# Keeping the gathered sum of hop zero in its PSUM bank until the residual step

### Which function is being tuned?

```python
def _L3_gnn_ref(X, A, Wv, bv, aw, ab, Wk, bk):
    ...
    transition = alpha_matrix / (jnp.sum(alpha_matrix, axis=-1, keepdims=True) + 1e-12)
    H = jnp.zeros(X.shape[:-1] + (d,), dtype=X.dtype)
    Xk = X
    for k in range(Wk.shape[0]):
        H = H + Xk @ Wk[k] + bk[k]
        Xk = jnp.einsum('bij,bjd->bid', transition, Xk)
    return jax.nn.relu(H)
...
x = _layernorm(x + _L3_gnn_ref(x, adj, ...), axis=-1)
```

### What was edited?

The first instruction of sum_out (twice, one per graph) now writes its sum over the gathered product in PSUM, where it wrote over y_out in SBUF. The relu and residual step then reads this operand from PSUM and not from SBUF, and writes y_out as before. sum_graph, the form for the last pair, is changed in the same way. The number of instructions, the waits and the order are the same, and so is the task that hands the bank back.

```diff
             def sum_out(t):
                 dve.wait_ge(S["gather_zero"], count("gather_zero", t.pair))
                 dve.wait_ge(S["bias_zero"], t.done())
-                for b in range(PAIR):
-                    y = of(y_out, t)[:, b]
-                    last = dve.scalar_tensor_tensor(y, halves(bank_of("gather_zero", t))[:, b], row_inv[:, t.pair, b:b + 1], y, ALU.mult, ALU.add)
+                bank = bank_of("gather_zero", t)
+                for b in range(PAIR):
+                    gathered = halves(bank)[:, b]
+                    last = dve.scalar_tensor_tensor(gathered, gathered, row_inv[:, t.pair, b:b + 1], of(y_out, t)[:, b], ALU.mult, ALU.add)
                 next_step(last)
-                dve.scalar_tensor_tensor(flat(of(y_out, t)), flat(of(y_out, t)), 0.0, flat(of(x3, t)), ALU.max, ALU.add).then_inc(S["sum_out"], 1)
+                dve.scalar_tensor_tensor(flat(of(y_out, t)), bank[:, :], 0.0, flat(of(x3, t)), ALU.max, ALU.add).then_inc(S["sum_out"], 1)
 
             def sum_graph(b, task, product):
                 def go(t):
                     dve.wait_ge(S[product], count(product, t.pair))
                     dve.wait_ge(S["bias_zero"], t.done())
-                    y = of(y_out, t)[:, b]
-                    next_step(dve.scalar_tensor_tensor(y, bank_of(product, t)[:, 0:F], row_inv[:, t.pair, b:b + 1], y, ALU.mult, ALU.add))
-                    next_step(dve.scalar_tensor_tensor(y, y, 0.0, of(x3, t)[:, b], ALU.max, ALU.add))
+                    y, gathered = of(y_out, t)[:, b], bank_of(product, t)[:, 0:F]
+                    next_step(dve.scalar_tensor_tensor(gathered, gathered, row_inv[:, t.pair, b:b + 1], y, ALU.mult, ALU.add))
+                    next_step(dve.scalar_tensor_tensor(y, gathered, 0.0, of(x3, t)[:, b], ALU.max, ALU.add))
```

### What did one profiled run look like?

The page is one execution under the profiler, slowest core; times in us unless marked ns, Lnnn a source line. Parts: engine busy times, 40 slices in busy tenths (PEclk is TensorE's granted clock), DMA queues, the critical chain, the costliest instruction groups (busy, mean ns, idle before and its releaser), DMA issues.

```text
span 206.6 us, 4810 instructions; the slowest of 8 cores (206.1 to 206.6 us)
## 1 busy us (share of the span) xinstructions
PE 195.9 (95%) x1525; PEld 188.6 (91%) x1525; DVE 160.4 (78%) x527; ACT 146.4 (71%) x322; POOL 146.9 (71%) x260
## 2 busy tenths in 40 slices
PE   8899899999999999999999999999999999999940
PEld 8799899999999979999899889999999999999930
DVE  1654777686485799985999789986599995998993
ACT  5679889999983898756874874584539977757522
POOL 5396999999999988098684911287957594765783
PEclk9999999999999999999999999999999999999996
DMA  4899986567100000000000000001000023011004
GB/s 130 233 285 255 290 237 191 150 180 199 51 29 2 2 3 0 0 3 0 2 2 3 0 0 3 2 16 40 0 3 0 0 93 89 27 56 51 30 24 152
DMA packets 10261, 14.62 MB, mean 71 GB/s; under 512 B 1398, under 2 KB 5884, under 8 KB 10236
## 3 DMA queue, kind: packets, MB, share of 16 engines
q1 hardware_dynamic: 10236, 14.31, 23.7%
HBM read 12.21 MB, written 2.10 MB: 69 GB/s over the span
## 4 chain that ended last, share of the span: by engine, by line
PE 81%; DMA 5%; DVE 5%; SPq 4%; POOL 2%; issue 1%; POOLq 0%
PE bank L818 22%; PE bank L819 21%; PE bank L820 21%; DMA adj_in<-in_nodes_t 5%; PE bank L939 4%; PE bank L980 3%; PE bank L838 3%; PE bank L999 3%; SPq L614 2%; SPq L562 1%; PE bank L970 1%; PE bank L1049 1%; PE bank L848 1%; SPq L558 1%; POOL units_middle L766 1%
## 5 line engine op out<-in xcount | busy, mean ns | idle before, releaser
L818 PE MATMUL bank<-w_hi,units_split 128*128 128x256 f32 (+1 forms) x160 | 50.3, 314 | 1.6 <-DVE w_lo L1332 0.9
L819 PE MATMUL bank<-w_lo,units_split 128*128 128x256 f32 (+1 forms) x160 | 48.7, 305 | 0.0
L820 PE MATMUL bank<-w_hi,units_split 128*128 128x256 f32 (+1 forms) x160 | 48.7, 304 | 0.0
L818 PEld LDWEIGHTS bank<-w_hi,units_split 128*128 128x128 f32 x160 | 30.2, 189 | 3.0 <-DVE w_lo L1332 1.1
L820 PEld LDWEIGHTS bank<-w_hi,units_split 128*128 128x128 f32 x160 | 30.1, 188 | 1.4
L819 PEld LDWEIGHTS bank<-w_lo,units_split 128*128 128x128 f32 x160 | 30.2, 188 | 1.0
L742 POOL TENSOR_TENSOR rstd<-variance_eps,minus_half 128x2 f32<-128x2 f32 x39 | 27.3, 700 | 3.1
L1160 ACT ACTIVATE units_middle<-units_middle,offset,rstd 128x256 f32<-128x256 f32 x48 | 26.0, 592 | 4.3 <-POOL offset L745 4.1
L1370 DVE TENSOR_TENSOR units_split<-bank,units_split 128x512 fp32r<-128x512 f32 x32 | 21.5, 681 | 5.3 <-ACT units_split L1150 5.2
L1385 DVE BATCH_NORM_STATS2 stats<-units_middle 128x6 f32<-128x256 f32 x48 | 17.4, 410 | 4.1 <-POOL units_middle L766 4.1
L818 PE MATMUL bank<-wk_hi,units_split 128*128 128x256 f32 x64 | 18.4, 288 | 0.0
(11 more groups left out here) (180 smaller groups left out, 669.6 us busy)
## 6 DMA issues: line engine op xcount, KB each, us to landing
xT_in<-in_nodes_t SPq DMA_DIRECT2D x8, 256.0 KB, 8.2
x_in<-in_nodes SPq DMA_DIRECT2D x8, 256.0 KB, 3.5
out<-y_out SPq DMA_DIRECT2D x7, 256.0 KB, 2.0
adjT_in<-in_nodes_t SPq DMA_DIRECT2D x8, 128.0 KB, 7.0
adj_in<-in_nodes_t SPq DMA_DIRECT2D x8, 128.0 KB, 8.6
masks_in<-in_nodes SPq DMA_DIRECT2D x8, 128.0 KB, 5.6
adj_c<-in_nodes_t SPq DMA_DIRECT2D x8, 128.0 KB, 3.2
units_wide<-in_w SPq DMA_DIRECT2D x2, 512.0 KB, 4.4
```

Source lines behind the costliest of these rows:

```text
L818: pe.matmul(dst, rows[0], columns[0], start=start, stop=False)
L819: pe.matmul(dst, rows[0], columns[1], start=False, stop=False)
L820: return pe.matmul(dst, rows[1], columns[0], start=False, stop=stop)
```

### How fast was the old version?

| | before |
|---|---|
| device time, median of three runs | 209.65 us |
| span of the profiled execution, slowest core | 206.6 us |
| spans of the 8 cores in it | 206.1 to 206.6 us |
| TensorE matmul busy | 195.9 us (95%) |
| VectorE busy | 160.4 us (78%), 527 instructions |
| ScalarE busy | 146.4 us (71%) |
| GpSimd busy | 146.9 us (71%) |
| chain that ended last | TensorE 81%, DMA 5%, VectorE 5% |

### Did it help?

The edit hardly moved the run time (-0.34%).

| | before | after |
|---|---|---|
| device time, median of 22 runs each | 209.83 us | 209.18 us |
| span of the profiled execution, slowest core | 206.6 us | 207.3 us |
| spans of the 8 cores in it | 206.1 to 206.6 us | 205.2 to 207.3 us |
| GpSimd busy | 146.9 us | 144.7 us |
| ratio of the times | | 0.9966, 95% interval 0.9951 to 0.9980 |

The kernel became faster by 0.34%, or about 0.7 us, a little outside the 0.3% that the prediction gave as likeliest, and inside its range. Runs at 227 us and more, with one die at a lower clock, are in the medians but not in the ratio.

The account below looks back on a forecast made before the run. TensorE was taken to bind the kernel up to 193.8 us, then VectorE until the last norm. The terms -0.24 + 0.10 + 0.10 came to about zero, giving 209.6 us, range 209.1 to 210.3 us.

Parts of the forecast that it names:

- only a step with both tensors in SBUF is stretched by GpSimd: Tail: the 128x512 residual step took 0.99 us beside a GpSimd SBUF instruction; sums reading a bank kept their normal 0.88 us.
- The saving at the step of pair 6: Tail, the one 128x512 residual step: falls from 0.99 to about 0.74 us, 0.24 us less.
- a read from PSUM costs 50 ns more than one from SBUF: Residual steps: 740 against 691 ns at 128x512, 475 against 424 at 128x256; 0.10 us for the last pair's two steps.
- The price of writing the sum to PSUM: Four sums in the tail: estimated, from no row, at 0 to 0.05 us each, 0.1 us in all.
- The rival: Tail's four sums: reading and writing one bank halves the rate, adding 1.1 us, 210.7 us; slower by over 0.3% got 0.15.
- nothing ahead of the tail reaches the end: Before 193.8 us: seven touched tasks beside busy TensorE return a bank or slot a few tens of ns earlier or later.
- the chain runs on VectorE until the last norm with hardly a gap: From 193.8 us, where TensorE stops binding, to the last norm: VectorE carries the chain with hardly a gap.

### Why was the prediction right in its range and wrong in its sum?

The prediction said 209.6 us (209.1 to 210.3), most likely within 0.3% of before. The kernel took 209.18 us against 209.83 us in runs beside it, a ratio of 0.9966 (0.9951 to 0.9980). So it lies 0.08 us inside the lower end of the range, and faster by over 0.3% had been given a chance of 0.08. The mechanism of the gain was forecast, but the sum was zero where 0.36 us was shown, because two costs were taken that were small or absent and one gain was put at nothing.

The main cause of the gain is that VectorE's residual step (relu, then adding x3) and GpSimd no longer hold each other up. Before the change, the 128x512 step with both tensors in SBUF took 0.69 us undisturbed and 0.98 us in the tail, where a GpSimd instruction on SBUF was still running when it began. With the sum written to PSUM but the step still reading SBUF it took 0.97 us, and the kernel gained nothing (ratio 1.0012, 0.9990 to 1.0034). With the read from PSUM alone the step took 0.69 us, and the mean span of the cores fell by 0.44 us. With both tensors in SBUF and the GpSimd instruction cut to half its width the step took 0.73 us.

- That only a step with both tensors in SBUF is stretched by GpSimd was forecast and held, though one such step, beside a GpSimd instruction on a single element per partition, was not stretched (0.42 us). The saving at the step of pair 6 was put at 0.24 us and measured 0.29 us.
- That a read from PSUM costs 50 ns more than one from SBUF was the term that failed. The prediction compared a bank-reading form of 740 ns with an all-SBUF form of 691 ns, and 475 with 424 ns. Those pairs also differ in a second thing: the slower ones take their scalar per partition from an SBUF column (dn_col, row_inv), the faster ones a constant. With the constant kept and the tensor moved to PSUM, the step took 691 and 424 ns, no more than before. So 0.10 us of cost in the last pair was not there. The kernel before had a line that shows it: a step of the same operation that reads a bank and an SBUF tensor with a constant takes 412 ns at 128x256, against 475 ns with a column. So, by the rows of one trace, the price lies with the column scalar; no run changed that alone.

```profile
L1345 DVE SCALAR_TENSOR_TENSOR units_wide<-bank,units_wide x4: 411/412/414, 67.0 to 68.0; 128x256 f32<-128x256 f32 x4
```

- The price of writing the sum to PSUM was put at up to 0.05 us each and measured 0.01 us each (484 instead of 476 ns), under 0.04 us for the four of the tail instead of 0.10 us. The rival, in which an instruction that reads and writes one bank runs at half its rate (four times 0.27 us), did not occur.
- That nothing ahead of the tail reaches the end was wrong. The forecast looked at the steps touched, which were to move by tens of ns (one, of pair 3, in fact took 0.92 us), and not at GpSimd, whose instructions beside them took 1.24 instead of 0.74 us. A half microsecond lost there near 167 us made GpSimd hand TensorE an operand later near 174 us. The 50 matmuls around it took 6.06 us before and 5.95 us after, 6.07 us with only the write moved, where GpSimd was still stretched, and 5.98 us with only the read moved. So 0.08 to 0.11 us came from there, 0.07 us of it at the one matmul that waited.
- That the chain runs on VectorE until the last norm with hardly a gap holds up to 202.9 us; the last microsecond ahead of the norm is GpSimd's. Nothing of the sum hangs on it.

The sum then reads -0.29 at the step, about +0.03 for the writes and -0.11 at TensorE, -0.37 us. From the 501st matmul (when the input has come in) to the last VectorE start, the traces have 138.71 us before and 138.34 us after, 0.36 us less before rounding. The forecast was about zero.

The rest of the measured 0.7 us is open. 0.36 us would be a ratio of 0.9983, just outside the interval of the whole change (up to 0.9980) and inside that of the kernel with the last pair left as it was (0.9945 to 0.9984). The mean of the eight cores' spans fell by 0.42 us with the last pair left as it was and by 0.44 us with the read alone, each with a standard error near 0.1 us, which is 0.36 us within the noise. How far the slowest core lies above that mean makes up the difference: 1.1 us before, 0.8 us with the last pair left as it was, 1.3 us with the read alone, in no order that follows the edits. For the whole change the mean span was 206.39 us, 0.52 us below that of before, but those runs were not taken side by side. No trace shows a further gain: ahead of the 501st matmul the cores of one profile scatter, at 64.5 to 65.2 us before, 64.1 to 66.2 us after, and 64.4 to 67.0 us with only the write moved.

The Trainium skill, SBUF — State Buffer, section "Who interferes with whom", states that a VectorE instruction with two SBUF inputs contends with a GpSimd instruction that reads SBUF, and that one with at most one SBUF input, outside the 2-port perf modes, does not contend. The trace agrees: 0.98 and 1.23 us with two SBUF tensors, by order of start, and 0.69 and 0.74 us with one. The Trainium skill, SBUF — State Buffer, section "SBUF: two separate sides", states that whichever starts first holds the port pair for its whole instruction while the other fully blocks. Here the one that started second is the one stretched, but it lost 0.14 us less than the overlap each time (0.29 of 0.43 us for the step of the tail), and a step of 0.42 us that lay wholly beside a GpSimd instruction of 0.55 us on one element per partition lost nothing. The measurement decides.

The Trainium skill, VectorE: DVE Perf Modes, section "The TRN2 errata — SBUF-src ops pay a fixed extra latency per instruction", has a table with a larger fixed cost for a PSUM source than for an SBUF source (120 against 58 cycles). At 0.96 GHz that would be an estimate of 65 ns more for each residual step. This case differs: 691 ns from either place, and the measurement decides. The Trainium skill's formula in that section of VectorE: DVE Perf Modes, (N+151)/0.96 for an fp32 tensor_tensor gives 691 ns at 512 and, as an estimate, 424 ns at 256, and both fit this scalar_tensor_tensor from either place.

### What carries over to other kernels?

Where VectorE and GpSimd both work on SBUF, look at the spread of one VectorE line, not its mean: here 691/692/979 ns (shortest, median, longest) was the sign of a wait, and GpSimd instructions beside the normal ones had paid too. Reading one of the two tensor inputs from PSUM, where it lay anyway, ended it for both engines in this kernel. Count the gain at the engine that was held as well as at the one that is changed. Before a price is read from two rows, check that they differ in that one operand only.

### What did the runs show of the hardware that was not expected?

- VectorE wrote its sum over its own input in PSUM at almost the price of a write to SBUF: 484 against 476 ns at 128x256.
- A residual step read a 128x512 fp32 tensor from PSUM in the same 691 ns as from SBUF.
- A GpSimd instruction on two elements per partition was stretched as much as a large one: 0.65 instead of 0.20 us beside the long residual step of the tail, as 1.23 instead of 0.74 us at 128x256.
- The instruction that started second lost about 0.14 us less than the overlap, in every place on core 4 where one was stretched by over 0.1 us (0.29 of 0.43 us, 0.23 of 0.37 us, 0.49 of 0.62 us).
